# The order of VectorE's tile in a two-layer convolution kernel: residual, sum and both statistics first, then the router in one go, then the products

## The chip, the cores and the metric

One core of one Trainium2 chip. The metric is device time in microseconds of one execution. The kernel before takes 4603.89 us, the median of three runs (4597.0 to 4625.27).

## The reference

The input `x` has 16 images of 32 channels and 256 x 256 pixels, float32. Two layers follow each other, and each adds its result to its input:

```python
x = x + _L0_conv_ref(_gn(x), ...)     # layer 0
x = x + _L1_conv_ref(_gn(x), ...)     # layer 1: one 3x3 convolution, 32 to 32 channels, with bias
# _gn: group norm, 16 groups of two channels, mean and variance over a whole image
# layer 0, per pixel:
g = jnp.mean(x, axis=(2, 3))
h = jax.nn.relu(g @ gw1.T + gb1)
logits = (h @ gw2.T + gb2)[:, :, None, None] + jnp.einsum('bchw,nc->bnhw', x, sw) + sb[None, :, None, None]
weights = jax.nn.softmax(logits, axis=1)          # 4 operations; the two largest are kept and rescaled to sum 1
out = x * w[:, 0:1]
out = out + _conv2d(x, k1, kb1, 1) * w[:, 1:2]    # 3x3
out = out + _conv2d(x, k2, kb2, DIL) * w[:, 2:3]  # 3x3, dilation 2
out = out + _avgpool3x3(x) * w[:, 3:4]
```

Layer 1 normalizes with statistics of the whole image that layer 0 made, so it can start on an image only when layer 0 has finished it.

## The kernel before

**Tiling.** An image is 64 groups of four rows; a unit (`u`, 16 per image) is four such groups, a tile is half a unit, 128 partitions (4 rows by 32 channels) x 512. There are 256 units in all; step `s` works on unit `s` of layer 0 and unit `s - 18` of layer 1, in two tiles (`t` = 0, 1; tile number `k = 2s + t`). So the first 18 steps have layer 0 alone, and the last 18 layer 1 alone.

**Engines.** Each engine has its own program, written out in order; nothing reorders it, and semaphores tie the engines together. In a step:

- TensorE transposes the router's weights of the next unit (L879), computes the logits of the unit after that (L870), and then for each tile spreads weights (L889), runs the 3x3 convolution into `p_v` (L898), spreads again, runs the dilated convolution into `p_dil` (L908), the pooling into `p_pool` (L918) and layer 1's convolution into `p_l` (L898).
- VectorE runs, per tile: the residual of layer 1 of the tile before (L607, `image<-p_l,image`), the sum that ends layer 0 of the tile before (L591, `image<-p_v,base`), that tile's own statistic (L597, for layer 1), the x statistic of a tile 22 units ahead (L408, for layer 0's norm), and three products (L618 in `p_v`, L624 and L630 in `rw`). The router of unit `s + 2` has 17 small instructions in 13 numbered operations: 1 is L525, 2 is L531 (three comparisons) and L533, 3 is L536 to L540, 4 is L543 and L545, 5 is L548, 6 is L552, 7 is L557, 8 is L560, 9 is L565, 10 is L568, 11 is L572, 12 is L578, 13 is L581. Operations 1 to 6 run in tile 0 and 7 to 13 in tile 1. Operation 7 waits for ScalarE's exponential (L731), which waits for operation 4.
- ScalarE copies the three weights `rw` out of PSUM (L759; the third waits for GpSimd's second addition of the tile before, `READERS[3]`), makes `base` (L753), copies the weights' row (L742), and makes the scaled and the high part of the next inputs of both layers (L712, L722).
- GpSimd subtracts to get the low part of layer 0 (L801), adds the second product to `base` (L808) and then the third (L811), and subtracts for layer 1 (L801).
- SP issues all transfers from one queue.

**Order and waits around the change.** `order` in `step` of VectorE's program (L665) lists, by name, from which stream the next piece comes. The statistics of an image are finished by `finish_stats`, in stages that stand in the order as `early`, `late`, `mid1` and `late1` and do something only at `u` = 10 to 13 (layer 0 of the next image) and at `u` = 0 (layer 1). The sum waits for `v1_weighted` and `pool_added`:

```python
dve.wait_ge(v1_weighted, k + 1)
dve.wait_ge(pool_added, k + 1)
nc.vector.tensor_tensor(image[:, image_q(g, t), :], p_v1[t][:], base[t][:], ALU.add).then_inc(out0_ready, 1)
```

GpSimd's `add_weighted(k)` waits for `dil_weighted` (the second product of tile `k`) before the first addition and for `pool_weighted` (the third product) before the second, which gives `pool_added`.

Of the kernel before, what the change touches and what calls it, by code (L numbers as in the profile page):

```python
# [62 lines left out]
def build(nc, x, gw1t, gb1, gw2t, gb2, sb_, swt, k1t, kb1, k2t, kb2, l1t, l1b, avg, ident, select, vpool, out):  # L63
# [13 lines left out]
    with ExitStack() as ctx:  # L77
# [319 lines left out]
        def _(dve):  # L397
            def x_stats(g, t):
                j = g * TU + t
                n, u = place(g)  # L400
                if g < STAT_AHEAD:
                    dve.wait_ge(x_in[g % X_LOADS], x_count(g))
                    src = image[:, image_q(g, t), :]
                else:
                    i = j - STAT_AHEAD * TU
                    dve.wait_ge(xs_in[i % X_TILES], 16 * (i // X_TILES + 1))
                    src = xs[i % X_TILES][:]
                nc.vector.bn_stats(bst[0][:, u * TU + t, :], src.rearrange("p q w -> p (q w)")).then_inc(bst_step[0], 1)  # L408

            nc.vector.memset(flat[:, 0:starts[-1]], 0.0).then_inc(stage_zero, 1)  # L410
# [232 lines left out]
            def ends(s):  # L643

                stages = {}
                if x_event(s, 0) is not None:
                    n = x_event(s, 0)
                    x_ends[n], x_gates[n] = finish_stats(0, n), gate(n)
                    stages.update(early=x_ends[n], late=x_ends[n])
                if x_event(s, 1) is not None:  # L650
                    stages.update(late=x_ends[x_event(s, 1)], late1=x_ends[x_event(s, 1)])
                if x_event(s, 2) is not None:
                    stages.update(late1=x_gates[x_event(s, 2)])
                if x_event(s, 3) is not None:
                    stages.update(late=x_gates[x_event(s, 3)])
                if out0_event(s) is not None:
                    n = out0_event(s)
                    out0_ends[n] = finish_stats(1, n)
                    stages.update(early=out0_ends[n], late=out0_ends[n], mid1=out0_ends[n], late1=out0_ends[n])
                return stages  # L660

            def step(s):
                router = router_stages(s + 2) if has(s + 2) else nothing()
                stages = ends(s)
                order = (("residual", "router", "router", "sum", "router", "router", "sum", "early", "product",  # L665
                          "product", "router", "product", "router", "late", "x"),
                         ("residual", "router", "router", "sum", "router", "router", "sum", "router", "product",
                          "mid1", "router", "router", "product", "late1", "product", "x"))
                for t in range(TU):
                    k = s * TU + t  # L670
                    streams = dict(sum=sum_stages(k - 1), residual=residual(k - LAG * TU - 1),
                                   product=product_stages(k), x=x_stage(s + STAT_AHEAD, t))
                    for name in order[t]:
                        next({**streams, **stages, "router": router}.get(name, nothing()), None)
                    assert all(next(stream, None) is None for stream in streams.values())
                assert next(router, None) is None
# [150 lines left out]
        def _(pe):  # L827
# [94 lines left out]
            def step(n, u):  # L922

                live = not isinstance(n, int)
                s = n * NU + u
                runs0 = live or has(s)
                runs1 = live or has(s - LAG)
                x_runs = runs0 and (live or n + 1 < NS)
                out0_end = u == 0 and (live or 0 < n <= NS)
                if x_runs and u == X_END + 1:  # L930
                    pe.wait_ge(sq_in[0], 4 * n + 4 + 1)
                if x_runs and u == X_END + 2:
                    pe.wait_ge(sq_in[0], 4 * n + 4 + 2)
                if x_runs and u == X_END + 3:
                    pe.wait_ge(hid_done, n + 2)
                if x_runs and u == X_END + 4:
                    pe.wait_ge(gate_ready, n + 2)
                if u == 1 and (live or 0 < n <= NS):
                    pe.wait_ge(sq_in[1], 2 * n)
                if live or has(s + 1):  # L940
                    transpose_weights(n, u + 1)
                if live or has(s + 2):
                    logits(n, u + 2)
                for t in range(TU):
                    k = n * NT + u * TU + t
                    if runs0:
                        if t == 0:
                            pe.wait_ge(w_row_ready, s + 1)
                        spread(n, u, t, (1, 2))
                        if t == 0:  # L950
                            pe.wait_ge(seams_in[0][u % 2], seams_count(n, u))
                        need(pe, out0_ready, k - 1)
                        vertical(p_v1[t], w_v1, 0, u, t).then_inc(v1_psum, 1)
                    if t == 1 and out0_end:
                        group_var(1, n - 1)
                    if runs0:
                        spread(n, u, t, (3,))
                        if t == 0:
                            pe.wait_ge(dil_in[u % 2], dil_count(n, u))
                        need(pe, dil_weighted, k)  # L960
                        dilated(u, t).then_inc(dil_psum, 1)
                    if t == 0 and x_runs and u == X_END:
                        group_mean(0, n + 1)
                    if t == 0 and x_runs and u == X_END + 1:
                        logits_read(n, u)
                        group_var(0, n + 1)
                    if t == 0 and x_runs and u == X_END + 2:
                        logits_read(n, u)
                        gate_hidden(n + 1)
                    if t == 0 and x_runs and u == X_END + 3:  # L970
                        logits_read(n, u)
                        gate_bias(n + 1)
                    if runs0:
                        need(pe, pool_weighted, k)
                        pooled(u, t).then_inc(pool_psum, 1)
                    if t == 0 and out0_end:
                        group_mean(1, n - 1)
                    if runs1:
                        v = (u - LAG) % NU
                        if t == 0:  # L980
                            pe.wait_ge(seams_in[1][v % 2], seams_count(n + (u - LAG) // NU, v))
                        need(pe, out_ready, k - LAG * TU)
                        vertical(p_l1, w_l1, 1, v, t).then_inc(l1_psum, 1)
# [66 lines left out]
```

## Time and profile before

| | |
|---|---|
| median of three runs | 4603.89 us |
| profiled execution, its own time | 4600.95 us |
| its span | 4599.1 us, mean granted TensorE clock 0.989 |
| busy: TensorE | 4355.5 us (95%) |
| busy: VectorE | 4052.6 us (88%) |
| busy: ScalarE | 2889.8 us (63%) |
| busy: GpSimd | 2421.2 us (53%) |

The page names engines as PE (TensorE), DVE (VectorE), ACT (ScalarE), POOL (GpSimd) and SP. A busy share is an average over stretches with different limits: the first 18 steps, 236 steps with both layers, and the end with layer 1 alone. A row of busy time by window gives the window, its length, then for each engine the busy time and the number of instructions, then the granted clock (1.00 is the full clock), the DMA engines' busy share and GB/s. A timeline row gives the start of an instruction in us from the start of the span, its recorded length, engine, line, operation and tiles, and in brackets the engine's idle time before it and what ended it. VectorE's instructions overlap a little: the next may start before the recorded end of the one before.

### The profile page before, as it was taken

The numbers are of one execution on the slowest core, as the hardware profiler recorded it, in microseconds if no ns is written. First come the engines' busy times: TensorE is split into PE (matmuls) and PEld (weight loads), VectorE is DVE, ScalarE is ACT, GpSimd is POOL, SyncE is SP. The second block draws the span as 40 slices with busy tenths as digits, with TensorE's granted clock in tenths as the row PEclk, the third lists the DMA queues.
The fourth block names the chain that finished last, engine by engine and source line by source line (L and its number), as shares of the span: only waits on it lengthen the run. The fifth ranks groups of instructions, "written<-read, shape, count | busy, mean of one in ns | idle before, by whom it ended". The sixth has DMA issues, their size and how long they took to land.

```text
span 4599.1 us, 205869 instructions
## 1 busy us (share of the span) xinstructions
PE 4355.5 (95%) x86720; PEld 2449.8 (53%) x86720; DVE 4052.6 (88%) x8955; ACT 2889.8 (63%) x4719; POOL 2421.2 (53%) x2052
## 2 busy tenths in 40 slices
PE   4889999999999999999999999999999999999996
PEld 2545555555555545555555555555655555555552
DVE  7999989889898988998989898899998999888861
ACT  3566666666666666666666666666666666666654
POOL 2545555555555545555555555555555555555542
PEclk9999999999999999999999999999999999999999
DMA  6668889898898888888888898888888888887865
GB/s 191 160 152 231 240 223 241 222 240 240 228 236 229 232 216 227 239 233 227 227 235 235 219 239 211 236 230 229 239 220 237 231 236 237 232 211 198 213 164 172
DMA packets 350701, 1018.55 MB, mean 221 GB/s; under 512 B 74608, under 2 KB 93264, under 8 KB 349776
## 3 DMA queue, kind: packets, MB, share of 16 engines
q1 hardware_dynamic: 349776, 1005.30, 82.8%
q8 instruction: 693, 11.35, 1.1%
q14 instruction: 232, 1.90, 0.1%
HBM read 257.38 MB, written 134.22 MB: 85 GB/s over the span
## 4 chain that ended last, share of the span: by engine, by line
PE 71%; DVE 19%; issue 6%; SPq 1%; DMA 1%; ACT 1%; POOL 1%; DVEq 0%; ACTq 0%; POOLq 0%
PE p_l L898 17%; PE p_dil L908 17%; PE p_v L898 16%; PE p_pool L918 11%; PE p_w L889 6%; PE p_misc L870 2%; DVE beats L531 2%; DVE image L591 2%; DVE bst L408 2%; DVE p_v L618 2%; DVE image L607 1%; DVE rw L624 1%; DMA seams<-norm 1%; DVE rw L630 1%; DVE diff L552 1%
## 5 line engine op out<-in xcount | busy, mean ns | idle before, releaser
L801 POOL TENSOR_TENSOR norm<-scaled,norm 128x512 f16<-128x512 f32 x1024 | 1136.8, 1110 | 1823.8 <-ACT norm L722 1823.8
L759 ACT ACTIVATE rw<-p_w 128x512 f32<-128x512 f32 x1536 | 869.7, 595 | 1471.0 <-PE p_w L889 1426.3
L898 PE MATMUL p_l<-norm,w_l 128*32 128x512 f16 x9216 | 1101.1, 381 | 43.5 <-DVE image L607 22.0
L908 PE MATMUL p_dil<-dil_wins,w_v 128*32 128x512 f16 x18432 | 1117.5, 383 | 9.7 <-issue 9.7
L898 PE MATMUL p_l<-seams,w_l 128*32 128x512 f16 x9216 | 1104.0, 381 | 7.2 <-issue 7.2
L898 PE MATMUL p_v<-seams,w_v 128*32 128x512 f16 x9216 | 1102.8, 381 | 3.3 <-issue 3.3
L898 PE MATMUL p_v<-norm,w_v 128*32 128x512 f16 x9216 | 1100.0, 381 | 5.4 <-issue 5.3
L712 ACT ACTIVATE scaled<-image,coef 128x512 f32<-128x512 f32 x1024 | 829.4, 810 | 109.7 <-POOL norm L801 69.6
L722 ACT ACTIVATE norm<-image,coef 128x512 f16<-128x512 f32 x1024 | 824.8, 805 | 6.0 <-DMA seams<-norm 4.9
L808 POOL TENSOR_TENSOR base<-base,rw 128x512 f32<-128x512 f32 x512 | 662.3, 1294 | 252.8 <-DVE rw L624 252.5
L918 PE MATMUL p_pool<-seams,w_pool 128*32 128x512 f16 x6144 | 766.5, 381 | 1.1 <-issue 1.1
L918 PE MATMUL p_pool<-norm,w_pool 128*32 128x512 f16 x6144 | 763.2, 381 | 3.9 <-issue 3.9
L908 PEld LDWEIGHTS p_dil<-dil_wins,w_v 128*32 128x32 f16 x18432 | 524.0, 96 | 401.9 <-issue 33.1
L811 POOL TENSOR_TENSOR base<-base,rw 128x512 f32<-128x512 f32 x512 | 655.0, 1279 | 78.1 <-DVE rw L630 40.9
L898 PEld LDWEIGHTS p_l<-norm,w_l 128*32 128x32 f16 x9216 | 473.9, 95 | 365.9 <-DMA seams<-norm 30.5
L898 PEld LDWEIGHTS p_v<-seams,w_v 128*32 128x32 f16 x9216 | 491.6, 96 | 277.8 <-issue 17.6
L898 PEld LDWEIGHTS p_l<-seams,w_l 128*32 128x32 f16 x9216 | 497.1, 95 | 164.0 <-issue 8.1
L889 PE MATMUL p_w<-w_row,sel 128*32 128x256 f16 x12288 | 532.4, 275 | 47.1 <-ACT rw L759 46.0
L607 DVE SCALAR_TENSOR_TENSOR image<-p_l,image 128x512 f32<-128x512 f32 x512 | 350.9, 685 | 255.9 <-PE p_l L898 255.4
L898 PEld LDWEIGHTS p_v<-norm,w_v 128*32 128x32 f16 x9216 | 466.9, 96 | 130.0 <-issue 5.8
L624 DVE SCALAR_TENSOR_TENSOR rw<-p_dil,kbs,rw 128x512 f32<-128x512 f32 x512 | 382.1, 746 | 84.4 <-PE p_dil L908 83.0
L889 PEld LDWEIGHTS p_w<-w_row,sel 128*32 128x32 f16 x12288 | 315.9, 96 | 215.8 <-ACT rw L759 53.5
(90 smaller groups left out, 5655.2 us busy)
## 6 DMA issues: line engine op xcount, KB each, us to landing
seams<-norm SPq DMA_DIRECT2D x832, 325.0 KB, 5.5
dil_wins<-norm SPq DMA_DIRECT2D x1856, 130.0 KB, 3.5
image<-in_x SPq DMA_DIRECT2D x256, 512.0 KB, 5.8
out_y<-image SPq DMA_DIRECT2D x256, 512.0 KB, 3.9
xs<-in_x SPq DMA_DIRECT2D x468, 256.0 KB, 6.1
seams<-norm SPq DMA_DIRECT2D x192, 260.0 KB, 4.4
dil_wins<-norm SPq DMA_DIRECT2D x192, 97.5 KB, 2.9
seams<-norm SPq DMA_DIRECT2D x192, 65.0 KB, 4.1
```

The lines of the kernel that those rows point to most:

```text
L607: nc.vector.scalar_tensor_tensor(dst, p_l1[:], 1.0 / (X_SCALE * W_SCALE), dst, ALU.mult, ALU.add).then_inc(out_ready, 1)
L624: nc.vector.scalar_tensor_tensor(rw[2][:], p_dil[:], kbs[:, 1:2], rw[2][:], ALU.add, ALU.mult).then_inc(dil_weighted, 1)
L712: nc.scalar.activation(scaled[layer][:], src, ACT.Identity, bias=c[:, 3:4], scale=c[:, 2:3]).then_inc(scaled_ready[layer], 1)
L722: nc.scalar.activation(norm[layer][:, norm_q(u, t), HI, PADW:PADW + W], src, ACT.Identity, bias=c[:, 3:4], scale=c[:, 2:3]).then_inc(hi_re ...
L759: nc.scalar.activation(rw[m][:], p_w[spread_bank(k % TU, m)][:], ACT.Copy, scale=UNSCALE[m]).then_inc(rw_ready, 1)
L801: nc.gpsimd.tensor_tensor(dst[:, :, LO, :], scaled[layer][:], dst[:, :, HI, :], ALU.subtract).then_inc(lo_ready[layer], 1)
L808: nc.gpsimd.tensor_tensor(base[t][:], base[t][:], rw[2][:], ALU.add).then_inc(dil_added, 1)
L811: nc.gpsimd.tensor_tensor(base[t][:], base[t][:], rw[3][:], ALU.add).then_inc(pool_added, 1)
L889: last = mm(p_w[spread_bank(t, m)][b * C:b * C + C, g, :], sel[m - 1][:, t * QT + g, b * C:b * C + C], w_row[:], start=True, stop=True)
L898: last = mm(dst[b * C:b * C + C, :, :], weights[:, kw, wp, tap * C:tap * C + C], rows, start=m == 0, stop=m == len(todo) - 1)
L908: last = mm(p_dil[b * C:b * C + C, :, :], w_v2[:, kw, wp, C * (b // 2):C * (b // 2) + C], win[:, (EVEN, ODD)[b % 2], t * QT:t * QT + QT, x ...
L918: last = mm(p_pool[b * C:b * C + C, :, :], w_pool[:, kw % 2, tap * C:tap * C + C], rows, start=m == 0, stop=m == len(todo) - 1)
```

## The change

In a tile, VectorE's pieces are put into another order: residual, sum, x statistic and own statistic at the front, then all router operations of the tile in one run, then the three products. The stage `early` of layer 0's statistics becomes `first` and stands between sum and x statistic. Because the x statistic of the next image now follows the aggregation directly, it waits for that aggregation (`need(dve, mean_in[0], n)`), and TensorE's two `group_mean` products wait for the router's first operation (`logits_read`), since they write into the PSUM bank that it reads.

```diff
--- before.py
+++ after.py
@@ -405,6 +405,8 @@
                     i = j - STAT_AHEAD * TU
                     dve.wait_ge(xs_in[i % X_TILES], 16 * (i // X_TILES + 1))
                     src = xs[i % X_TILES][:]
+                if u == 0 and t == 0:
+                    need(dve, mean_in[0], n)
                 nc.vector.bn_stats(bst[0][:, u * TU + t, :], src.rearrange("p q w -> p (q w)")).then_inc(bst_step[0], 1)
 
             nc.vector.memset(flat[:, 0:starts[-1]], 0.0).then_inc(stage_zero, 1)
@@ -646,7 +648,7 @@
                 if x_event(s, 0) is not None:
                     n = x_event(s, 0)
                     x_ends[n], x_gates[n] = finish_stats(0, n), gate(n)
-                    stages.update(early=x_ends[n], late=x_ends[n])
+                    stages.update(first=x_ends[n], late=x_ends[n])
                 if x_event(s, 1) is not None:
                     stages.update(late=x_ends[x_event(s, 1)], late1=x_ends[x_event(s, 1)])
                 if x_event(s, 2) is not None:
@@ -662,10 +664,10 @@
             def step(s):
                 router = router_stages(s + 2) if has(s + 2) else nothing()
                 stages = ends(s)
-                order = (("residual", "router", "router", "sum", "router", "router", "sum", "early", "product",
-                          "product", "router", "product", "router", "late", "x"),
-                         ("residual", "router", "router", "sum", "router", "router", "sum", "router", "product",
-                          "mid1", "router", "router", "product", "late1", "product", "x"))
+                order = (("residual", "sum", "first", "x", "sum", "early") + ("router",) * 6 +
+                         ("product", "product", "product", "late"),
+                         ("residual", "sum", "x", "sum") + ("router",) * 7 +
+                         ("product", "mid1", "product", "late1", "product"))
                 for t in range(TU):
                     k = s * TU + t
                     streams = dict(sum=sum_stages(k - 1), residual=residual(k - LAG * TU - 1),
@@ -960,6 +962,7 @@
                         need(pe, dil_weighted, k)
                         dilated(u, t).then_inc(dil_psum, 1)
                     if t == 0 and x_runs and u == X_END:
+                        logits_read(n, u)
                         group_mean(0, n + 1)
                     if t == 0 and x_runs and u == X_END + 1:
                         logits_read(n, u)
@@ -974,6 +977,8 @@
                         need(pe, pool_weighted, k)
                         pooled(u, t).then_inc(pool_psum, 1)
                     if t == 0 and out0_end:
+                        if live or has(s + 2):
+                            logits_read(n, u)
                         group_mean(1, n - 1)
                     if runs1:
                         v = (u - LAG) % NU
```

VectorE, the front of the first tile of a step in the middle of the program, from the residual on; before:

```order
L607 SCALAR_TENSOR_TENSOR image<-p_l,image 128x512
L525 SCALAR_TENSOR_TENSOR logit<-p_misc,rbias 128x128
L531 TENSOR_TENSOR beats<-logit 128x96
L531 TENSOR_TENSOR beats<-logit 128x64
L531 TENSOR_TENSOR beats<-logit 128x32
L533 TENSOR_TENSOR top<-logit 128x64
L591 TENSOR_TENSOR image<-p_v_1,base 128x512
L536 TENSOR_TENSOR diff<-beats 128x128
L538 TENSOR_TENSOR diff<-beats 128x128
L540 TENSOR_TENSOR top<-top 128x32
L543 TENSOR_TENSOR diff<-diff 128x128
L545 TENSOR_TENSOR logit<-logit,top 128x128
```

and with the change (line numbers are 2 higher):

```order
L609 SCALAR_TENSOR_TENSOR image<-p_l,image 128x512
L593 TENSOR_TENSOR image<-p_v_1,base 128x512
L410 BN_STATS bst<-xs 128x6
L599 BN_STATS bst<-image 128x6
L527 SCALAR_TENSOR_TENSOR logit<-p_misc,rbias 128x128
L533 TENSOR_TENSOR beats<-logit 128x96
L533 TENSOR_TENSOR beats<-logit 128x64
L533 TENSOR_TENSOR beats<-logit 128x32
L535 TENSOR_TENSOR top<-logit 128x64
```

The sum comes directly behind the residual, then x statistic and own statistic, and the router's operations begin only there.

VectorE, the rest of the same tile up to the next residual; before, from the own statistic on:

```order
L597 BN_STATS bst<-image 128x6
L618 SCALAR_TENSOR_TENSOR p_v_0<-p_v_0,kbs,rw 128x512
L624 SCALAR_TENSOR_TENSOR rw<-p_dil,kbs,rw 128x512
L548 TENSOR_TENSOR diff<-beats 128x128
L630 TENSOR_TENSOR rw<-p_pool,rw 128x512
L552 TENSOR_TENSOR diff<-diff 128x128
L408 BN_STATS bst<-xs 128x6
L607 SCALAR_TENSOR_TENSOR image<-p_l,image 128x512
```

and with the change, from the last operations of the batch on:

```order
L547 TENSOR_TENSOR logit<-logit,top 128x128
L550 TENSOR_TENSOR diff<-beats 128x128
L554 TENSOR_TENSOR diff<-diff 128x128
L620 SCALAR_TENSOR_TENSOR p_v_0<-p_v_0,kbs,rw 128x512
L626 SCALAR_TENSOR_TENSOR rw<-p_dil,kbs,rw 128x512
L632 TENSOR_TENSOR rw<-p_pool,rw 128x512
L609 SCALAR_TENSOR_TENSOR image<-p_l,image 128x512
```

Router operations 5 and 6 (L548 and L552; L550 and L554 with the change) stood behind the second and third product and now stand ahead of the first; the x statistic has left the end of the tile. In the second tile operations 7 to 13 are gathered in the same way between own statistic and first product.

## Rows read from the trace of the kernel before

**Rows 1.** Busy time by stretch: window, length, PE, PEld, DVE, ACT, POOL, clock, DMA.
```profile
67.43:336.37 268.94, 238.51 (x4800) 134.57 (x4801) 255.20 (x583) 159.94 (x267) 132.85 (x109) 0.98 0.63 153
336.37:4436.79 4100.42, 3998.46 (x79936) 2258.28 (x79937) 3701.93 (x8156) 2650.83 (x4342) 2230.92 (x1888) 0.99 0.87 228
```

**Rows 2.** The same view for two single steps.
```profile
2615.98:2632.55 16.57, 16.57 (x342) 9.28 (x339) 15.11 (x33) 10.86 (x18) 9.47 (x9) 1.00 0.88 243
111.54:125.68 14.14, 12.72 (x267) 7.20 (x267) 13.97 (x32) 8.26 (x14) 7.34 (x6) 1.00 0.67 165
```

**Rows 3.** The same view, sum over the 14 pairs of steps at image changes.
```profile
sum 563.91, PE 506.50 PEld 266.63 DVE 490.87 ACT 344.76 POOL 263.37; mean PE 36.18 PEld 19.05 DVE 35.06 ACT 24.63 POOL 18.81
```

**Rows 4.** Timeline of VectorE, one step: start, length, line, tiles.
```profile
2407.08 0.68 DVE L591 TENSOR_TENSOR image<-p_v,base 128x512 f32<-128x512 f32 x1
...
2410.20 0.75 DVE L624 SCALAR_TENSOR_TENSOR rw<-p_dil,kbs,rw 128x512 f32<-128x512 f32 x1
...
2412.85 0.68 DVE L408 BATCH_NORM_STATS2 bst<-xs 128x6 f32<-128x512 f32 x1
2413.46 0.69 DVE L607 SCALAR_TENSOR_TENSOR image<-p_l,image 128x512 f32<-128x512 f32 x1
...
2415.31 0.68 DVE L591 TENSOR_TENSOR image<-p_v,base 128x512 f32<-128x512 f32 x1
...
2417.12 0.75 DVE L618 SCALAR_TENSOR_TENSOR p_v<-p_v,kbs,rw 128x512 f32<-128x512 f32 x1
2417.78 0.22 DVE L578 CAST w_px<-logit 128x128 f16<-128x128 f32 x1
...
2418.24 0.74 DVE L624 SCALAR_TENSOR_TENSOR rw<-p_dil,kbs,rw 128x512 f32<-128x512 f32 x1
```

**Rows 5.** Timeline of VectorE in the first stretch.
```profile
153.83 0.75 DVE L624 SCALAR_TENSOR_TENSOR rw<-p_dil,kbs,rw 128x512 f32<-128x512 f32 x1
```

**Rows 6.** Timeline of GpSimd there; in brackets idle time before and releaser.
```profile
154.72 1.28 POOL L808 TENSOR_TENSOR base<-base,rw 128x512 f32<-128x512 f32 x1 [1.21 <-DVE rw L624]
156.07 1.32 POOL L811 TENSOR_TENSOR base<-base,rw 128x512 f32<-128x512 f32 x1
```

**Rows 7.** Timeline of ScalarE there.
```profile
156.09 0.60 ACT L759 ACTIVATE rw<-p_w 128x512 f32<-128x512 f32 x1 [0.26 <-POOL base L808]
```

**Rows 8.** Timeline of VectorE, two router batches run in one go.
```profile
54.36 0.27 DVE L525 SCALAR_TENSOR_TENSOR logit<-p_misc,rbias 128x128 f32<-128x128 f32 x1
54.67 0.49 DVE L531 TENSOR_TENSOR beats<-logit 128x96 f32<-128x96 f32 x3
...
56.69 0.29 DVE L552 TENSOR_TENSOR diff<-diff 128x128 f32<-128x128 f32 x1
...
61.31 1.37 DVE L531 TENSOR_TENSOR beats<-logit 128x96 f32<-128x96 f32 x3
...
64.53 0.29 DVE L557 SCALAR_TENSOR_TENSOR expo<-diff,expo 128x128 f32<-128x128 f32 x1
...
66.31 1.06 DVE L581 TENSOR_TENSOR w_px<-logit,w_px 128x128 f16<-128x128 f32 x1
```

**Rows 9.** Timeline of GpSimd beside the second batch.
```profile
61.24 1.09 POOL L801 TENSOR_TENSOR norm<-scaled,norm 128x512 f16<-128x512 f32 x1 [1.78 <-ACT norm L722]
```

**Rows 10.** Timeline of ScalarE in the step of rows 4.
```profile
2408.24 0.60 ACT L759 ACTIVATE rw<-p_w 128x512 f32<-128x512 f32 x1 [0.61 <-PE p_w L889]
...
2416.07 0.60 ACT L759 ACTIVATE rw<-p_w 128x512 f32<-128x512 f32 x1 [0.61 <-PE p_w L889]
```

**Rows 11.** Timeline of GpSimd in the step of rows 4.
```profile
2410.39 1.09 POOL L801 TENSOR_TENSOR norm<-scaled,norm 128x512 f16<-128x512 f32 x1 [3.72 <-ACT norm L722]
...
2418.49 1.09 POOL L801 TENSOR_TENSOR norm<-scaled,norm 128x512 f16<-128x512 f32 x1 [3.19 <-ACT norm L722]
```

**Rows 12.** Groups by line: busy, mean ns of one, idle before.
```profile
L466 DVE BATCH_NORM_AGGREGATE mv<-bst 128x2 f32<-128x192 f32 x16 | 16.1, 1005 | 0.0
```

**Rows 13.** DMA issues: count, KB each, median us from issue to landing.
```profile
xs<-in_x SPq DMA_DIRECT2D x468, 256.0 KB, 6.1
```

## The prediction

> **What bounds the kernel now.** I read the stages first, then single steps, then the engines inside a step. The stretch in which both layers run holds 236 steps (18 to 253) in 4100.42 us, 17.37 a step; TensorE is busy in 3998 of it. The 18 steps before it, in which only layer 0 runs, take 268.94, 14.94 each [rows 1]. An undisturbed step of the long stretch takes 16.57 us with TensorE busy for all of it and VectorE for 15.11; a step of the first stretch takes 14.14, with TensorE at 12.72 and VectorE at 13.97 [rows 2]. So TensorE sets the long stretch, and VectorE sets the first one. The 14 pairs of steps at a change of image take 563.91 together, 40.28 a pair against 33.14 for two plain steps [rows 3]; the remaining 208 steps average (4100.42 - 563.91) / 208 = 17.00.
>
> A bound that costs nothing today is a **circle** through VectorE and GpSimd. The sum of tile k-1 waits for GpSimd's second addition (`pool_added`); that addition follows the first; the first waits for the second product of the same tile; and VectorE, in its order, issues the second product of tile k only after the sum of tile k-1. Today the second product starts 3.12 us (2407.08 to 2410.20) and 2.93 us (2415.31 to 2418.24) after the sum [rows 4]. The way back to the next sum: second product to first addition 0.89 (153.83 to 154.72) [rows 5, 6], first to second addition 1.35, the second addition 1.28 to 1.32, I take 1.28 (the first's own length) [rows 6], and the release of VectorE. No row shows that release; ScalarE, released by the first addition at 156.00, starts at 156.09 [rows 6, 7]. I take that 0.09, as it is GpSimd's release of another engine; bounds are 0 and the 0.14 from VectorE to GpSimd (154.58 to 154.72). Way back: 0.89 + 1.35 + 1.28 + 0.09 = 3.61. The circle of a step is 3.12 + 2.93 + 2 x 3.61 = 13.27 us, so 3.3 are to spare under 16.57.
>
> **The change, part by part.**
>
> *Order of a tile.* Nothing is added to VectorE's work. But between sum and second product now lie the x statistic, the sum's own statistic, all router operations and the first product. A 128x512 pass of recorded 0.68 lets the next start after 0.61 (2412.85 to 2413.46); sum and both statistics are such passes: 1.83. First product to its successor: 0.66 [rows 4]. Router operations in one go have been run already, at the start, with GpSimd away: operations 1 to 6 from 54.36 to the last one's end at 56.98, and as a next instruction starts 0.07 before a recorded end, 2.55. Operations 7 to 13: 64.53 to 66.31, plus 0.29 less 0.07 for the last, 2.00 [rows 8]. So sum to second product is 1.83 + 2.55 + 0.66 = 5.04 in the first tile of a step, 4.49 in the second. With 2 x 3.61 the circle is **16.75 us**: from 3.3 to spare it goes to 0.2 too long. It hides nowhere: the third product and the residual run while GpSimd adds, but the sum cannot.
>
> *Collisions with GpSimd.* In the second batch at the start the three comparisons (L531) took 1.37, with a GpSimd subtraction recorded from 61.24 to 62.33; the same three alone took 0.49 [rows 8, 9]. So one costs 0.88, and the comparisons ran from 62.19, 0.14 before GpSimd's recorded end. I take 0.88. The Trainium skill (SBUF — State Buffer, "A bandwidth-pool intuition that's wrong") says that the loser is blocked until the other's end plus about 115 ns. By that, as an estimate, the same hit would cost 1.14, the step worked out below would be two times 0.26 longer, and the time 94 us above my sum; the row shows less.
>
> *Where the new batch lies.* Once the circle is the longest thing, ScalarE's third weight copy of tile k waits for the same second addition (`READERS[3]`) as the sum. From the third copy to GpSimd's layer-0 subtraction are 2.15 us (2408.24 to 2410.39) in the first tile and 2.42 (2416.07 to 2418.49) in the second, where the row copy lies between [rows 10, 11]. The batch begins 1.83 after the sum and lasts until 4.38 or 3.83. So each subtraction falls into the batch: no chance hit, the two are tied to one event. In the first tile it costs 0.88. In the second it arrives at 2.42, in the middle of the batch, behind which fewer two-input operations are left; bounds are 0 and 0.88, and I take half, 0.44. The step: 16.75 + 0.88 + 0.44 = **18.07**; bounds 16.75 and 18.51. While TensorE still leads, the subtraction comes behind the batch; VectorE falls back by 0.2 a step, and within some three steps it is hit. So I count three of the 14 plain steps of an image at 16.75, eleven at 18.07.
>
> *The statistics' stages.* `first` now stands between sum and x statistic, so its aggregation of 1.0 us [rows 12] lies in the circle once an image: 15 in all. The other stages stay behind products or between them, and I leave a pair at 40.28: the x statistic moves ahead (0.61 later for the chain in the second tile, 0.61 earlier in the first). The three added waits (two for `logits_read` on TensorE, one for `mean_in` on VectorE) are for router operation 1 and for an aggregation on the same engine, both issued well before the waiting instruction; they cost nothing while TensorE comes to them a dilated product later, and if that cover goes, the wait is at most for own statistic and operation 1 (0.61 + 0.31), 29 times, 27 us; behind it on TensorE the pooled product or the layer-1 product is queued, and for that VectorE's third product or next residual. SP issues the same copies in the same order. The x tiles are loaded a step ahead and land after 6.1 us [rows 13]; the statistic in the first tile now wants them some 6 us earlier, with a step of 16.57 to hide it; a load that is late stalls the batch, us for us.
>
> **Sum.** Long stretch: 208 x (3 x 16.75 + 11 x 18.07) / 14 = 208 x 17.79 = 3700, plus 564 for the pairs, plus 15: 4279 against 4100, **+179**. First stretch: 18 x 18.07 = 325 against 269, **+56**. The tail, mostly layer 1, is left. The profiled execution took 4600.95 us, 0.06% under the median of 4603.89: 4601 + 235 = **4836**. Bounds of the same theory: with one collision a step (17.63), 0.44 less in each of the 163 + 18 = 181 steps that I count as hit, 4756; with two whole ones (18.51), 4916.
>
> **Rivals.**
> - *The circle without collisions*: GpSimd's subtractions find gaps. Long stretch 17.00 + 0.18 for 208 steps, +37; first stretch 18 x 16.75 = 301.5, +33: 4671. For it: today's undisturbed steps live with collisions and stay at 16.57. Against it: the tie to one event.
> - *The links are 0.2 shorter together*, the circle ends under 16.57 and only the first stretch grows: 18 x 16.5, +28: 4629, within 1%. It needs a release near 0, which takes 2 x 0.09 off, and no subtraction that catches a batch.
> - *Faster*: VectorE's work, not the circle, decides. In a first-stretch step its passes are 2 x (4 x 0.61 + 2 x 0.66) = 7.5, plus 4.55 of router: 12.1, against 13.97 busy; so 1.9 of collisions could go. The first stretch would fall to TensorE's 12.72 (-26), a pair by 3.8 (14 x 3.8 = 53): 4522. It decides only if sum to second product stays under 14.14 / 2 - 3.61 = 3.46 us; the links give 5.04.
> - *TensorE's clock*: with TensorE waiting 1.5 us a step the granted clock could fall. At a mean of 0.90 its 16.57 become 18.4, 0.34 over the circle: 181 x 0.34 = 62, 4898. The first stretch speaks against it: TensorE busy 89%, granted clock 0.98, 1.00 in the step shown [rows 1, 2]. The Trainium skill (TensorE: Matmul & The Clock Gate, "A second HAM failure mode: psum-queue depth-cycling") says that frequent short idling between groups of matmuls makes the clock go back and forth between half and full. That would be this case; the first stretch, the nearest thing here, disagrees.
>
> **Chances.** Circle with collisions 0.64 (4836), clock 0.08 (4898), circle alone 0.13 (4671), shorter links 0.10 (4629), faster 0.05 (4522). Within 1% is 4555 to 4647, about what a measurement of this kernel can tell from no change: slower 0.85, same 0.10, faster 0.05. The range goes from just under the circle alone, 4660, to past two whole collisions and the clock, 4950; outside lie shorter links, faster, and a little at the top.
>
> **What would show it.** The sum waits for GpSimd's second addition: from nothing to some 1.7 us a tile (3.61 less second product, third product and residual, 0.66 + 2 x 0.61), some 600 us in all. Undisturbed steps of 18 us in the later part of an image and 16.6 to 16.8 just after its change; the first 18 steps near 325 us. TensorE's busy share near 90%. Router operations 5, 6 and 8 back to their 0.2 to 0.3 us, and instead one long one among 2 and 3, and one among 8 to 11. I am wrong if the sum's wait for GpSimd stays small, or if steps are longer with the sum waiting for something else.

## The result, and the profile after

The changed kernel takes 4793.35 us (median of six runs, 4789.83 to 4822.55); the kernel before took 4601.2 beside it. The ratio is 1.0419, interval 1.0389 to 1.0448. The profiled execution took 4792.14 us for a span of 4790.3: 191.2 us more than the span before.

The busy times of the engines in after:

```profile
PE 4395.1 (92%) x86720; PEld 2416.7 (50%) x86720; DVE 3720.2 (78%) x8955; ACT 2908.5 (61%) x4719; POOL 2414.7 (50%) x2052
```

VectorE is busy 332 us *less* than before, and the kernel is 191 us longer. The chain of work that ended last, by engine, shows where the end is set now:

```profile
PE 35%; DVE 35%; issue 15%; POOL 12%; ACT 1%; DMA 1%; SPq 1%; DVEq 0%; POOLq 0%; ACTq 0%
```

Before, the same line gave TensorE 71%, VectorE 19%, GpSimd 1%. GpSimd's part is the new thing, and the table of waits (line waiting, line waited for: us in total, times, longest) names the link:

```profile
DVE image L593 <- POOL base L813: 481.0, 413, 2.3
```

The sum waits for GpSimd's second addition in 413 of 512 tiles; before, it never did. A large part of what reaches TensorE comes through the router, whose weights it transposes at the start of each step (L881, before L879). TensorE's wait there, after and before:

```profile
PE p_misc L881 <- DVE w_px L583: 110.3, 64, 7.2
PE p_misc L879 <- DVE w_px L581: 32.4, 21, 7.2
```

The busy time by stretch, columns and boundaries as in [rows 1]:

```profile
67.61:395.08 327.47, 264.57 (x4800) 138.11 (x4800) 240.57 (x583) 161.25 (x267) 132.68 (x109) 0.89 0.51 126
395.08:4629.63 4234.55, 4009.21 (x79936) 2220.67 (x79936) 3384.13 (x8156) 2668.01 (x4342) 2224.55 (x1888) 0.99 0.84 221
```

The first 18 steps take 58.5 us more than in [rows 1], the long stretch 134.1 more. The tail of layer 1 alone is 1.7 us shorter. Of the long stretch, the 14 pairs at image changes, 563.91 in [rows 3], now take:

```profile
sum 597.79, PE 507.56 PEld 265.48 DVE 479.53 ACT 348.10 POOL 281.67; mean PE 36.25 PEld 18.96 DVE 34.25 ACT 24.86 POOL 20.12
```

That is +33.9. The other 208 steps take (4234.55 - 597.79) / 208 = 17.48, against 17.00: +100.3. So 58.5 + 33.9 + 100.3 - 1.7 = 191.0, the whole difference but for 0.2 at the start.

**The circle.** VectorE's sums in the first tiles of steps 6 to 10 of an image (timeline; of the second tiles' rows only the sum at 2782.30 is shown):

```profile
2773.67 0.69 DVE L593 TENSOR_TENSOR image<-p_v,base 128x512 f32<-128x512 f32 x1 [0.51 <-POOL base L813]
...
2778.68 0.74 DVE L626 SCALAR_TENSOR_TENSOR rw<-p_dil,kbs,rw 128x512 f32<-128x512 f32 x1
2782.30 0.69 DVE L593 TENSOR_TENSOR image<-p_v,base 128x512 f32<-128x512 f32 x1 [0.39 <-POOL base L813]
...
2790.35 0.69 DVE L593 TENSOR_TENSOR image<-p_v,base 128x512 f32<-128x512 f32 x1 [0.62 <-POOL base L813]
...
2807.04 0.69 DVE L593 TENSOR_TENSOR image<-p_v,base 128x512 f32<-128x512 f32 x1 [0.74 <-POOL base L813]
...
2823.73 0.69 DVE L593 TENSOR_TENSOR image<-p_v,base 128x512 f32<-128x512 f32 x1
...
2840.47 0.69 DVE L593 TENSOR_TENSOR image<-p_v,base 128x512 f32<-128x512 f32 x1 [0.28 <-POOL base L813]
2841.08 1.01 DVE L468 BATCH_NORM_AGGREGATE mv<-bst 128x2 f32<-128x192 f32 x1
```

Four sums follow each other at 16.68 to 16.69 us: that is the circle, forecast as 16.75. From sum to second product are 5.01 us (2773.67 to 2778.68; forecast 5.04), and from there to the next sum 3.62 (forecast 3.61). TensorE's step is 16.57, so the sum slides back by 0.12 a step, and its wait grows from 0.51 over 0.62 to 0.74.

**The collision.** One step that is not hit and one that is, with all engines:

```profile
2772.35:2788.93 16.58, 16.58 (x343) 9.50 (x339) 13.16 (x33) 10.86 (x18) 9.32 (x8) 1.00 0.84 227
2893.81:2911.80 17.99, 17.11 (x341) 9.11 (x342) 14.46 (x36) 11.08 (x18) 9.52 (x8) 1.00 0.84 216
```

VectorE in the second one:

```profile
2897.91 0.69 DVE L593 TENSOR_TENSOR image<-p_v,base 128x512 f32<-128x512 f32 x1 [1.57 <-POOL base L813]
...
2900.02 1.39 DVE L533 TENSOR_TENSOR beats<-logit 128x96 f32<-128x96 f32 x3
...
2903.81 0.74 DVE L626 SCALAR_TENSOR_TENSOR rw<-p_dil,kbs,rw 128x512 f32<-128x512 f32 x1
...
2907.44 0.69 DVE L593 TENSOR_TENSOR image<-p_v,base 128x512 f32<-128x512 f32 x1 [1.62 <-POOL base L813]
...
2910.43 0.68 DVE L574 SCALAR_TENSOR_TENSOR logit<-expo,rden 128x128 f32<-128x128 f32 x1
```

and GpSimd beside it:

```profile
2900.05 1.18 POOL L803 TENSOR_TENSOR norm<-scaled,norm 128x512 f16<-128x512 f32 x1 [1.19 <-ACT norm L724]
...
2906.06 1.28 POOL L813 TENSOR_TENSOR base<-base,rw 128x512 f32<-128x512 f32 x1
2907.30 1.09 POOL L803 TENSOR_TENSOR norm<-scaled,norm 128x512 f16<-128x512 f32 x1
2909.85 1.11 POOL L803 TENSOR_TENSOR norm<-scaled,norm 128x512 f16<-128x512 f32 x1 [1.46 <-ACT norm L724]
```

The subtraction of layer 0 starts 2.14 and 2.41 us after the sum, in the middle of the router's batch. The three comparisons take 1.39, where they take 0.50 in the other step; operation 11 (L574) takes 0.68 for 0.29. Sum to second product is 5.90 for 5.01. A hit step lasts 17.99.

### The profile page after: what moved, and what is told of

Read it like the earlier page. It is cut to its first block, busy times and chain, and to the rows that moved or that the text cites. A ratio compares the mean times of both kernels' runs of the same rounds, so it can differ in the third digit from the quotient of the medians.

```text
span 4790.3 us, 205926 instructions
## 1 busy us (share of the span) xinstructions
PE 4395.1 (92%) x86720; PEld 2416.7 (50%) x86720; DVE 3720.2 (78%) x8955; ACT 2908.5 (61%) x4719; POOL 2414.7 (50%) x2052
## 4 chain that ended last, share of the span: by engine, by line
PE 35%; DVE 35%; issue 15%; POOL 12%; ACT 1%; DMA 1%; SPq 1%; DVEq 0%; POOLq 0%; ACTq 0%
PE p_l L900 9%; PE p_dil L910 8%; PE p_v L900 8%; POOL base L813 8%; PE p_pool L920 5%; DVE rw L626 5%; DVE image L593 4%; DVE bst L599 4%; POOL base L810 3%; DVE beats L533 3%; PE p_w L891 3%; DVE logit L574 2%; DVE rden L570 1%; PE p_misc L872 1%; DVE diff L545 1%
## 5 line engine op out<-in xcount | busy, mean ns | idle before, releaser
L761 ACT ACTIVATE rw<-p_w 128x512 f32<-128x512 f32 x1536 | 885.3, 595 | 1349.2 <-PE p_w L891 1060.1
L900 PE MATMUL p_v<-seams,w_v 128*32 128x512 f16 x9216 | 1114.0, 385 | 0.5 <-issue 0.4
L900 PE MATMUL p_v<-norm,w_v 128*32 128x512 f16 x9216 | 1111.8, 385 | 0.4 <-issue 0.4
L593 DVE TENSOR_TENSOR image<-p_v,base 128x512 f32<-128x512 f32 x512 | 353.1, 690 | 482.2 <-POOL base L813 481.0
L910 PEld LDWEIGHTS p_dil<-dil_wins,w_v 128*32 128x32 f16 x18432 | 514.3, 96 | 400.2 <-issue 24.7
```

What stands on the lines that cost most here:

```text
L761: nc.scalar.activation(rw[m][:], p_w[spread_bank(k % TU, m)][:], ACT.Copy, scale=UNSCALE[m]).then_inc(rw_ready, 1)
L900: last = mm(dst[b * C:b * C + C, :, :], weights[:, kw, wp, tap * C:tap * C + C], rows, start=m == 0, stop=m == len(todo) - 1)
L910: last = mm(p_dil[b * C:b * C + C, :, :], w_v2[:, kw, wp, C * (b // 2):C * (b // 2) + C], win[:, (EVEN, ODD)[b % 2], t * QT:t * QT + QT, x ...
```

## The experiments

Each was timed beside the kernel before; ratios are against it, with their intervals. "After" is the changed kernel, from which all but one start. Where a cut of code has lines with + alone, they replace the two lists of `order` in after.

### Without the collision

```diff
-                nc.gpsimd.tensor_tensor(dst[:, :, LO, :], scaled[layer][:], dst[:, :, HI, :],
+                w_ = W if layer else W // 4
+                nc.gpsimd.tensor_tensor(dst[:, :, LO, 0:w_], scaled[layer][:, :, 0:w_], dst[:, :, HI, 0:w_],
                                         ALU.subtract).then_inc(lo_ready[layer], 1)
```

The rest of the low part is set to zero once at the start (not printed here).

> The changed kernel, but GpSimd's layer-0 subtraction covers only the first quarter of each row (64 of 256 columns; the rest of the low part stays zero), so the instruction that runs into the router batch is about a quarter as long. Circle with collisions: the circle itself stays 16.7 us a step (5.0 + 4.4 from sum to second product, 2 x 3.62 back), the collisions of 0.90 and 0.39 shrink to 0.2 at most, so hit steps of 18 us disappear and steps are 16.6 to 16.9; time 4620 to 4690. Rival 1 (the exponential: ScalarE now waits 323 us for router operation 4, before 42, and what it does next comes late): the wait stays, 4770 to 4800. Rival 2 (the three added waits): 4770 to 4800.

Measured: 4658.79, ratio 1.0114 (1.0082 to 1.0145). Only 32 of the 208 ordinary steps are over 17.5 us, against 97 in after and 26 before, and the 208 average 16.99 (17.00 before). What is left is in the first stretch, 310.6 us (before 268.9), and the pairs, 583.6. The sum still waits:

```profile
DVE image L595 <- POOL base L816: 413.9, 355, 2.6
```

So 134.6 of the 192 us hang on the length of this subtraction. Its earlier end alone explains little: what TensorE waited for the subtraction itself was 12.2 us in after and is 3.6 here. The time is near that of the prediction's rival of this name (4671), but by other parts: the rival had 33 us in the first stretch and 37 in the ordinary steps, and the run has 42 in the first stretch, 20 in the pairs and none in the ordinary steps.

### A shorter circle

The first addition works on one column of each row, so that this addition is 1.08 us shorter (0.20 for 1.28).

```diff
-                nc.gpsimd.tensor_tensor(base[t][:], base[t][:], rw[2][:], ALU.add).then_inc(dil_added, 1)
+                nc.gpsimd.tensor_tensor(base[t][:, :, 0:1], base[t][:, :, 0:1], rw[2][:, :, 0:1], ALU.add).then_inc(dil_added, 1)
```

> The changed kernel, but GpSimd's first addition adds one column instead of 512, which leaves the second product out of the result but keeps every wait. Circle with collisions: the way back shortens by about 1.1 us a tile, the circle to 14.5 a step, with both collisions 15.8, under TensorE's 16.57: no step of 18 us is left, the sum's wait for GpSimd falls below 100 us; time 4560 to 4630. Rival 1 (exponential) and rival 2 (added waits): the order of VectorE and ScalarE is untouched, 4770 to 4800.

Measured: 4617.07, ratio 1.0035 (1.0015 to 1.0055), and the pairs take 547.0 us, less than before. The total is met, the details are not: the sum still waits 188.1 us for GpSimd, and steps of the first stretch take 16.46. The timeline of GpSimd there shows why:

```profile
151.05 0.20 POOL L810 TENSOR_TENSOR base<-base,rw 128x2 f32<-128x2 f32 x1 [2.21 <-DVE rw L626]
151.64 1.28 POOL L813 TENSOR_TENSOR base<-base,rw 128x512 f32<-128x512 f32 x1 [0.40 <-DVE rw L632]
```

The second addition now waits for VectorE's third product: it starts 1.48 us after the second product (150.16 in VectorE's timeline), where it was 0.89 + 1.35 = 2.24. So a tile gains 0.76, not 1.08.

### The exponential moved

After shows a second wait that has grown, ScalarE's exponential for the router's batch (323.2 us, 42.0 before). Here it stands behind the parts of layer 1, so that it no longer holds them up.

```diff
-                    if t == 0 and has(s + 2):
-                        exps(s + 2)
                     ...
                     split1(s, t)
+                    if t == 0 and has(s + 2):
+                        exps(s + 2)
```

> The changed kernel, but ScalarE runs the exponential after the layer-1 parts of the first tile instead of ahead of them, so that its wait for router operation 4 no longer holds those up. Circle with collisions: nothing in the circle moves; 4770 to 4810. Rival 1 (exponential): most of the loss goes, 4600 to 4680. Rival 2: 4770 to 4800.

Measured: 4807.9, ratio 1.0437 (1.0401 to 1.0474). The wait is about halved and the time is no shorter:

```profile
ACT expo L733 <- DVE logit L547: 168.8, 103, 3.3
```

So the half of this wait that went was a symptom; the other half is still there, and what it costs was not tested.

### The added waits alone

The kernel before with the three added waits (`need(dve, mean_in[0], n)`, two of `logits_read`) and the old order.

> The kernel before with the three added waits alone (two of TensorE for router operation 1, one of VectorE for the aggregation), VectorE's order as before. Circle with collisions: no change, 4595 to 4625. Rival 2 (added waits): a good part of the 190 us, over 4650.

Measured: 4604.35, ratio 0.9999 (0.9986 to 1.0011). The waits cost nothing where the order is the old one.

### The x statistic back at the end

The stage `first` goes back to its place as `early` too, behind the sum's own statistic.

```diff
+                order = (("residual", "sum", "sum", "early") + ("router",) * 6 + ("product", "product", "product", "late", "x"),
+                         ("residual", "sum", "sum") + ("router",) * 7 + ("product", "mid1", "product", "late1", "product", "x"))
```

> The changed order, but the x statistic (and with it the aggregation's place) is back at the end of the tile, behind the products. Circle with collisions: two passes of 0.6 leave the circle, 16.7 becomes 15.5, so TensorE leads with 1.1 to spare; once a late transfer or a statistics stage has pushed VectorE back, collisions of 0.9 and 0.4 to 0.9 make it 16.8 to 17.3 and it stays hit until the image changes; first 18 steps 305 to 315 us; time 4640 to 4710. Rival (the batch itself: 17 dependent router operations without other work between them cost VectorE their own latencies): the batch is untouched, 4770 to 4800.

Measured: 4691.56, ratio 1.0182 (1.0162 to 1.0202). With one pass of 0.61 us a tile out of the circle, ordinary steps are at 17.04, near the 17.00 before, though the batch still runs in one go. Steps of the first stretch fall from 17.96 to 17.4 and it takes 315.1. The pairs stay long, 598.8.

### The batch ahead of the sum

Here too the stage `first` is `early` again.

```diff
+                order = (("residual",) + ("router",) * 6 + ("sum", "sum", "early", "product", "product", "product", "late", "x"),
+                         ("residual",) + ("router",) * 7 + ("sum", "sum", "product", "mid1", "product", "late1", "product", "x"))
```

> Router in one go as in the change, and the three products together behind it, but sum and own statistic behind the batch and the x statistic last. Circle with collisions: between sum and second product lie only own statistic and first product, 1.9, the circle is 11.0 a step and costs nothing, whatever the batch collides with; 4590 to 4640. Rival (the batch itself): the loss stays, 4750 to 4800.

Measured: 4688.66, ratio 1.0176 (1.0155 to 1.0196): a miss, by 49 us over the upper end. The circle is indeed gone: the sum waits for GpSimd once, 0.9 us, and the first stretch takes 275.4. The loss has moved elsewhere, 49 us of it to the image changes:

```profile
sum 613.32, PE 520.79 PEld 269.24 DVE 539.41 ACT 355.00 POOL 284.35; mean PE 37.20 PEld 19.23 DVE 38.53 ACT 25.36 POOL 20.31
```

TensorE waits there for the image's aggregation, which follows the last sum of the image and so now the batch as well (timeline of TensorE, first step of an image):

```profile
606.08 0.56 PE L849 MATMUL p_misc<-mv,avg_sb 128*128 128x1 f32 x2 [4.40 <-DVE mv L472]
```

This wait comes 14 times, 54.0 us in all (6 times, 10.8 us before). The ordinary steps lose 31 us more (17.15 in the mean, 17.00 before), most of it in step 10 of each image (18.7 us, 17.2 before), where the x aggregation now stands behind the batch as well and TensorE waits for it. I had looked only at what the sum waits for, not at who waits for the sum.

### Only the front, the router spread again

```diff
+                order = (("residual", "sum", "first", "x", "sum", "early", "router", "router", "router", "router",
+                          "product", "product", "router", "product", "router", "late"),
+                         ("residual", "sum", "x", "sum", "router", "router", "router", "router", "router",
+                          "product", "mid1", "router", "router", "product", "late1", "product"))
```

> The front of the change alone (residual, sum, both statistics first); the router's last operations stand between the products as before. Circle with collisions: two operations leave the stretch from sum to second product in the first tile, none in the second; circle 16.2, hit 17.1 to 17.8; first 18 steps 310 to 322 us; time 4660 to 4780. Rival (the batch itself): the batch is broken up, 4600 to 4650.

Measured: 4737.52, ratio 1.0282 (1.0261 to 1.0302). Two thirds of the loss stay although the batch is broken up again in part (operations 1 to 4 and 7 to 11 still run in one go); with operations 5 and 6 out of the circle the time is 56 us shorter than in after.

### The aggregation ahead of the sum

In most images the hit steps begin at step 10 or 11, where the stage `first` stands in the circle: in the timeline above the aggregation (L468) follows the sum at 2840.47.

```diff
-                order = (("residual", "sum", "first", "x", "sum", "early") + ("router",) * 6 +
+                order = (("residual", "first", "sum", "x", "sum", "early") + ("router",) * 6 +
```

> Kernel after with one piece moved: the first stage of layer 0's statistics (the aggregation of 1.0 us, once an image, at u=10) stands ahead of the sum instead of behind it, so it can lie in the sum's wait for GpSimd instead of in the circle. In the kernel after 97 of the 208 ordinary steps are over 17.5 us, and in most images they begin at u=10 or 11 and last to the image change. Theory 'the aggregation throws the image into the hit state': without it the circle is only 0.12 us a step too long, the hits begin later in an image or not at all; fewer than 75 long steps, u=11 to 13 under 17.5 us in the mean, 4735 to 4775 us in all. Rival 'the drift alone gets there': the sum has slid to the collision by u=10 or 11 in any case; 90 or more long steps and 4780 to 4800 us. The first 18 steps have no such stage and stay at 327 us by both.

Measured: 4774.58, ratio 1.0373 (1.0341 to 1.0405). 85 long steps, between the two theories, and a time at the upper edge of the first theory's range; in steps 10 and 11 the long steps fall from 17 to 6, but steps 11 to 13 average 17.8. VectorE from such a step 10 on:

```profile
2829.14 0.69 DVE L609 SCALAR_TENSOR_TENSOR image<-p_l,image 128x512 f32<-128x512 f32 x1 [1.18 <-PE p_l L900]
2829.75 1.01 DVE L468 BATCH_NORM_AGGREGATE mv<-bst 128x2 f32<-128x192 f32 x1
2830.67 0.63 DVE L593 TENSOR_TENSOR image<-p_v,base 128x512 f32<-128x512 f32 x1
...
2835.61 0.74 DVE L626 SCALAR_TENSOR_TENSOR rw<-p_dil,kbs,rw 128x512 f32<-128x512 f32 x1
...
2847.71 0.69 DVE L593 TENSOR_TENSOR image<-p_v,base 128x512 f32<-128x512 f32 x1 [0.90 <-POOL base L813]
...
2853.62 0.74 DVE L626 SCALAR_TENSOR_TENSOR rw<-p_dil,kbs,rw 128x512 f32<-128x512 f32 x1
```

The sum's own wait no longer covers the aggregation: the sum starts 1.66 after the step's begin (2829.01), is not hit (4.94 to the second product), starts one step later at 1.71 (step from 2846.00), and is hit (5.91). So it goes in all ten images that come to step 10 without a hit: the sum starts there at 1.65 or 1.66 (1.76 in one, which is hit at once), and step 11 is hit. In step 9 eight of the ten had it at 0.79 to 1.34, three or more steps of drift away from a hit. So the statistics' stages of step 10 (the aggregation, and `late` behind the third product) push an image over, from either side of the sum. What the drift alone would do is not shown, as no run leaves these stages out of step 10.

### An order that keeps the circle open

```diff
+                order = (("residual", "router", "first", "x", "router", "sum", "router", "router", "sum", "early",
+                          "product", "product", "router", "product", "late", "router"),
+                         ("router", "router", "router", "router", "residual", "router", "router",
+                          "product", "mid1", "router", "product", "late1", "product", "sum", "x", "sum"))
```

> An order that the circle suggests: in the first tile the sum between router operations 2 and 3, in the second the sum behind all products with both statistics, and four of the second tile's router operations ahead of its residual. Circle with collisions: nothing of the router lies between the second tile's sum and the next tile's way to its own, the circle is short and waits of VectorE for GpSimd are near zero; the first 18 steps and the image changes lose VectorE waits, 4540 to 4610. Rival (VectorE's total work decides): the same as before within 0.5%, 4580 to 4625.

Measured: 4533.13 (4521.7 to 4542.1), ratio **0.9838** (0.9815 to 0.9862): faster than both kernels, and 7 us better than expected. VectorE's longest waits are all for TensorE:

```profile
DVE rw L632 <- PE p_pool L918: 122.0, 239, 1.7
DVE rw L626 <- PE p_dil L908: 113.5, 273, 1.8
DVE image L609 <- PE p_l L898: 97.8, 40, 8.9
```

The pairs fall from 563.9 to 521.4, the first stretch from 268.9 to 255.7, ordinary steps from 17.00 to 16.94.

## Why the prediction was right, and where its sizes were off

The forecast was 4836, the time 4793.35, inside the range. The circle and the collisions tied to it are the ones forecast; how an image comes to be hit is not, and two terms of the sum were mis-sized. By its steps:

- **Circle.** 16.75 forecast, 16.69 measured; each link within 0.06. GpSimd's release of VectorE, for which no row stood, takes 0.10 (taken as 0.09). The shorter circle and the x statistic at the end confirm it: each takes its share of VectorE's or GpSimd's time out of the circle, and the time falls.
- **Collision price.** 0.88 and 0.44 forecast, 0.90 (5.90 less 5.01) and 0.39 (0.68 less 0.29) measured; the step 18.07 forecast, 17.99 measured. Operations 2 and 11 are the long ones; 5, 6 and 8 are back to 0.2 to 0.3. The estimate of 1.14 for the first one by the Trainium skill (SBUF — State Buffer, "A bandwidth-pool intuition that's wrong") is not borne out: the batch is held up by 0.90. The Trainium skill has its 115 ns there from descriptors that wait for VectorE; the prediction turned this round, and took it as the time at which the blocked instruction may start. The blocked one here is the second of the three comparisons, which runs for 1.11 from 2900.20. It ends 0.08 after the recorded end of the subtraction (2901.31 against 2901.23), and operation 11 in the second tile ends 0.15 after that of its subtraction. So in both the blocked instruction was over, not only free to start, about 0.1 after the other's end.
- **First stretch.** +56 forecast, +58.5 measured. Here the circle leads from the second step on. That the sum is so near is in part luck: ten steps take 17.9 to 18.0, but the first takes 16.3, two 17.1 and one 17.5, and four steps with stages of the statistics, which the forecast did not set apart, take 19.0 to 20.6.
- **Number of hit steps: mis-sized.** The 208 ordinary steps were forecast to gain 208 x (17.79 - 17.00) = 164, and 163 of them to be hit. They gained 100.3, and 97 are over 17.5 us. The step that failed is the way into the hit state: the working let VectorE fall back "by 0.2 a step" and be hit "within some three steps". It falls back by 0.12. Outside step 10, none of the eight sums that start between 1.5 and 1.66 us after the step's begin is hit, and of the 16 between 1.67 and 4.0 all are but one. From 1.10 that is five steps of sliding. In several images the sum is back at 0.7 to 0.9 after a step in which TensorE lost time (17.3 to 19.6 us, at steps 4 and 8, where the kernel before has such steps too; the profile names no engine and no transfer for it), and the sliding begins again. So nine images reach step 10 without a hit. In eight of them the sum lies at 1.07 to 1.69 there, and all eight go over in that one step, wherever it lies; the ninth has no x statistic in the circle any more and stays unhit in step 11. One of the eight, whose sum at 2840.47 is shown above:

```profile
2845.21 1.20 DVE L547 TENSOR_TENSOR logit<-logit,top 128x128 f32<-128x128 f32 x1
...
2847.51 0.74 DVE L626 SCALAR_TENSOR_TENSOR rw<-p_dil,kbs,rw 128x512 f32<-128x512 f32 x1
...
2849.73 1.32 DVE L480 SCALAR_TENSOR_TENSOR st<-st,mv 128x1 f32<-128x1 f32 x1
```

  The aggregation of `first` puts the batch 1.1 us back, where a subtraction catches its operation 4 (1.20 for 0.28): 7.04 to the second product. `late` (L480) then stands ahead of the second tile's sum, and step 11 begins with the sum at 4.0 to 4.1, hit. `first` was counted at 15 us; in these images it is what starts the hits.
- **Pairs at image changes: mis-sized.** Forecast unchanged, measured +33.9. Without collisions they are at 583.6, so 14 of it is collisions; with the shorter circle they fall to 547.0. The stages of the statistics lie in the circle now. GpSimd, for the second tile of the first step of an image:

```profile
2106.60 1.27 POOL L810 TENSOR_TENSOR base<-base,rw 128x512 f32<-128x512 f32 x1 [2.26 <-DVE rw L626]
2109.48 1.27 POOL L813 TENSOR_TENSOR base<-base,rw 128x512 f32<-128x512 f32 x1 [1.61 <-DVE rw L632]
```

The second addition waits 1.61 us for a third product that has the `late1` stage ahead of it; with 3.3 us to spare in the circle, that was hidden. I had counted 15 us for one such stage (`first`) and none for the others. The misses partly cancel. Forecast were +235 over before's span, measured +191: -64 in the ordinary steps, -15 since the stage `first` is already in their 100.3, +34 in the pairs, +1 in the first stretch and the tail together make -44.
- **The sum's wait.** Some 600 us forecast, 481.0 measured; 1.57 and 1.62 in a hit step, 1.7 forecast. The total is short for the same reason as the number of hit steps. TensorE's share: near 90% forecast, 92% measured.
- **Added waits.** Forecast at nothing: 0.9999 with the old order. With the new order TensorE does wait at the two new places of `logits_read`, up to 1.9 us each, where the forecast had at most 0.92:

```profile
PE p_misc L851 <- DVE logit L527: 17.2, 16, 1.9
```

  Whether this lengthens the run is not shown, as no run has the new order without them.
- **Rivals.** The clock rival falls: the long stretch has 0.99 as before, and where the clock did fall, in the first stretch, TensorE did not set the step (last section). The shorter links fall with the measured circle, "faster" with the 5.01 from sum to second product.

What stays open: what holds TensorE up in steps 4 and 8, and so whether the 97 would be the same in another kernel; and how the 19.7 us of the pairs' growth that is left without collisions divides between the stages.

## What to carry to other kernels

Where two engines hand a tile back and forth in program order, add up the whole circle, not the busy times: moving VectorE's work from behind a product to ahead of it made VectorE 332 us less busy and the kernel 191 us slower, and an order with the same instructions that keeps the sum's wait off the path gained 1.6%. A circle only 0.1 us too long is dear when there is a collision tied to the same event: a slow slide leads into it, and one longer piece in the circle, here a stage of the statistics, leads into it at once. And when a piece is moved, ask also who waits for it, since the batch ahead of the sum freed the circle and lost 49 us at the image changes. A cost that depends on a state is to be counted by how long the state takes to begin and what ends it.

## What the runs showed that I had not expected

**The clock in the first stretch.** The granted clock fell from 0.98 [rows 1] to 0.89, though the forecast took this stretch as evidence against a fall. The clock has two levels, 1.2 and 2.4 GHz, and a row's figure is the mean over its window. It goes up and down from step to step (busy time by step, columns as before):

```profile
137.71:155.67 17.96, 14.37 (x266) 7.42 (x267) 13.05 (x32) 8.38 (x14) 7.32 (x6) 0.89 0.53 129
155.67:172.75 17.08, 15.45 (x267) 7.75 (x267) 12.17 (x32) 8.26 (x14) 7.31 (x6) 0.82 0.46 109
172.75:190.73 17.98, 12.90 (x266) 7.00 (x267) 13.06 (x32) 8.37 (x14) 7.41 (x6) 1.00 0.60 146
```

This agrees with the Trainium skill (TensorE: Matmul & The Clock Gate, "A second HAM failure mode: psum-queue depth-cycling"), where frequent short idling lets the clock go back and forth. It cost nothing here: at 1.00 TensorE is busy for 12.90 of 17.98 us, at 0.89 for 14.37 of 17.96, and the step is as long; VectorE and GpSimd set it. In the long stretch, where a hit step leaves TensorE idle for 0.9 of 17.99 us, the clock stays at 0.99 to 1.00.

**Less busy by fewer collisions.** A step that is not hit has VectorE busy for 13.16 us, against 15.11 before [rows 2], for the same instructions: in the old order router operations 5, 6 and 8 stood where GpSimd works. Their groups in the kernel before (busy, mean ns of one, idle before):

```profile
L548 DVE TENSOR_TENSOR diff<-beats 128x128 f32<-128x128 f32 x256 | 139.2, 544 | 0.0
L552 DVE TENSOR_TENSOR diff<-diff 128x128 f32<-128x128 f32 x256 | 182.6, 713 | 0.1
L560 DVE TENSOR_TENSOR top<-expo 128x64 f32<-128x64 f32 x256 | 182.0, 711 | 8.8
```

In after the means are 291, 315 and 244 ns, the busy times 74.4, 80.6 and 62.6: 286 of the 332 us by which VectorE is less busy. Nothing came of it, as these operations stood beside TensorE's step and outside the circle; the collisions that take their place are fewer, and in it.
